# Dense blocks in memory for the adjacency pieces, x and the small parameters

**Trace summary.** How to read it: one execution, slowest core, us unless ns; L and a number is a source line. 1 busy time by engine, 2 the same in 40 slices (tenths; PEclk the granted TensorE clock), 3 DMA queues, 4 the chain that set the end, 5 groups by cost and what they waited for, 6 DMA issues and landing times.

```text
span 235.4 us, 3246 instructions; the slowest of 8 cores (221.8 to 235.4 us)
## 1 busy us (share of the span) xinstructions
PE 185.3 (79%) x920; PEld 121.6 (52%) x920; DVE 149.9 (64%) x447; ACT 127.9 (54%) x326; POOL 91.8 (39%) x128
## 2 busy tenths in 40 slices
PE   0000754798959989999999798959999977999974
PEld 0000321345543555444545566758689657678974
DVE  0111361557655768407946999995829998776983
ACT  2121232366764496144897599763469772497321
POOL 8200310111112337020064145481348794469762
PEclk9999999799995999999999999975559997799999
DMA  4988999999999800000020002000002100020103
GB/s 52 178 175 235 207 249 206 286 246 373 284 261 329 237 12 1 3 0 0 0 45 3 1 0 46 3 0 0 0 3 46 45 1 3 1 45 0 49 0 91
DMA packets 14770, 21.85 MB, mean 93 GB/s; under 512 B 2848, under 2 KB 8224, under 8 KB 14752
## 3 DMA queue, kind: packets, MB, share of 16 engines
q1 hardware_dynamic: 14752, 21.65, 36.0%
HBM read 19.55 MB, written 1.05 MB: 87 GB/s over the span
## 4 chain that ended last, share of the span: by engine, by line
PE 37%; DVE 22%; DMA 22%; issue 7%; SPq 6%; ACT 3%; POOL 1%; POOLq 0%; DVEq 0%; ACTq 0%
DMA work<-in_adj_t 22%; PE bank L1199 7%; PE bank L1233 6%; PE bank L1293 3%; DVE graph L923 3%; SPq L287 3%; PE bank L1349 2%; DVE graph L973 2%; DVE Mx L953 2%; PE bank L1246 2%; PE bank L1355 2%; PE bank L1350 2%; PE bank L1352 2%; DVE state L964 2%; DVE xdtb L937 2%
## 5 line engine op out<-in xcount | busy, mean ns | idle before, releaser
L1199 PE MATMUL bank<-graph,xd 128*128 128x512 f32 x80 | 43.6, 691 | 7.0 <-DVE xd L785 7.0
L759 DVE TENSOR_TENSOR graph<-graph,work 128x512 f32<-128x512 f32 (+7 forms) x26 | 22.0, 849 | 36.0 <-DMA work<-in_adj_t 36.0
L513 ACT ACTIVATE graph<-graph 128x512 f32<-128x512 f32 (+7 forms) x26 | 19.9, 766 | 41.1 <-DVE graph L759 41.1
L1213 PE MATMUL bank<-ident,graph 128*128 128x128 f32 x120 | 15.9, 277 | 30.5 <-ACT graph L513 30.5
L351 POOL TENSOR_TENSOR rsd<-deg,half 128x1 f32<-128x1 f32 x16 | 9.6, 597 | 67.5 <-DVE deg L772 67.5
L1213 PEld LDWEIGHTS bank<-ident,graph 128*128 128x128 f32 x120 | 13.4, 141 | 37.9 <-issue 26.1
L923 DVE SCALAR_TENSOR_TENSOR graph<-graph,cw 128x512 f32<-128x512 f32 x36 | 30.1, 840 | 0.5 <-ACT graph L574 0.3
L1199 PEld LDWEIGHTS bank<-graph,xd 128*128 128x128 f32 x80 | 16.9, 224 | 25.6 <-issue 21.1
L1293 PE MATMUL bank<-xnT,w_in 128*128 128x512 f32 x40 | 23.8, 685 | 0.0
L523 ACT ACTIVATE graph<-bank 128x512 f32<-128x512 f32 (+3 forms) x36 | 18.6, 527 | 8.1 <-PE bank L1213 8.0
L1233 PE MATMUL bank<-graph,xd 128*128 128x512 f32 x48 | 22.4, 598 | 0.0
(11 more groups left out here) (113 smaller groups left out, 391.5 us busy)
## 6 DMA issues: line engine op xcount, KB each, us to landing
graph<-in_adj SPq DMA_DIRECT2D x5, 448.0 KB, 10.2
work<-in_adj_t SPq DMA_DIRECT2D x5, 448.0 KB, 12.3
graph<-in_adj SPq DMA_DIRECT2D x5, 384.0 KB, 11.1
work<-in_adj_t SPq DMA_DIRECT2D x5, 384.0 KB, 12.4
graph<-in_adj SPq DMA_DIRECT2D x5, 320.0 KB, 8.0
work<-in_adj_t SPq DMA_DIRECT2D x5, 320.0 KB, 9.9
graph<-in_adj SPq DMA_DIRECT2D x6, 256.0 KB, 8.1
work<-in_adj_t SPq DMA_DIRECT2D x6, 256.0 KB, 8.9
```

The source lines that it names most:

```text
L513: a_.activation(cols, cols, ACT.Relu, accum_out=rsp[:, j, slot:slot + 1]).then_inc(relu_done, 1)
L759: v_.tensor_tensor(cols, cols, at[n % RING][:, 0:(b - a) * P], ALU.add).then_inc(added, 1)
L1199: ins = t_.matmul(p_lap[q][:, :], xd[:, k, :], S_[:, k, q * LT:(q + 1) * LT], start=(k == 0), stop=(k == KT - 1))
L1213: ins = t_.transpose(p_mir[m % 4][:, (i - i0) * P:(i - i0 + 1) * P], S_[:, i, k * P:(k + 1) * P], ident[:, :])
```

**Timings so far.**

- time, median of 3 runs: 235.51 us (234.69 to 238.46)
- profiled execution: 235.4 us (span of core 6, the slowest)
- spans of the 8 cores: 221.8 (core 0) to 235.4 us
- mean granted clock of the cores: 0.905 to 0.946
- PE, DVE, ACT, POOL busy: 79%, 64%, 54%, 39%
- HBM read: 19.55 MB

**Task.**

```python
# graph layer
h = layernorm(x)
A_norm = relu((adj + adj.T) * 0.5)
d = rsqrt(A_norm.sum(1))
x = x + relu((I - d[:, None] * A_norm * d[None, :]) @ (h @ gnn_W))
# Mamba-2 block, 4 heads of 64, state 64, chunks of 128
z, xBC, dt = split(layernorm(x) @ W_in)
xBC = silu(conv4(xBC) + conv_b);  dt = softplus(dt + dt_bias)
Y = chunked_scan(xBC, dt, -exp(A_log)) + xh * D
Y = rmsnorm(Y * silu(z)) * norm_w
x = x + (Y @ W_out) @ W_lin + b_lin
```

**Modification.** The host cuts `adj` and `adj.T` into the same 26 pieces and stores each as one dense block, so that a load reads 128 x columns x 4 bytes that lie together (before: 128 rows, 8 KB apart). x is stored by partition, so that a part of it is one run of bytes per partition (before: 512 B per row). `W_out_t`, `W_lin` and `norm_w` become one block with one load, the other eight parameters another, each already spread over 128 partitions. Places, order and ring in SBUF stay. One wait for `wc_mm` becomes one for `wc_done`, since `norm_w` now lies in a buffer that is written again later.

```diff
+PIECE_AT = [0]
+for _j, _a, _b in PIECES:
+    PIECE_AT.append(PIECE_AT[-1] + (_b - _a) * P * P)
+EARLY = {"W_out_t": DI, "W_lin": F, "norm_w": 2}
+LATE = {"W_in": 2 * DI + 2 * DS + H, "gnn_W": F, "conv_w": 3 * TAPS, "conv_b": 3, "D": 2, "dt_bias": H, "A_log": H, "b_lin": F}
...
-                    sp.dma_start(x1[:, part, :], x_rows[:, part, :]).then_inc(x_in[i], 16)
-                rows, cols = slice(j * P, (j + 1) * P), slice(a * P, b * P)
-                sp.dma_start(S_[:, j, cols], adj[rows, cols]).then_inc(piece_in[n], 16)
+                    sp.dma_start(x1[:, part, :], x[:, part, :]).then_inc(x_in[i], 16)
+                cols, take = slice(a * P, b * P), slice(PIECE_AT[n], PIECE_AT[n + 1])
+                sp.dma_start(S_[:, j, cols], adj[take].rearrange("(p c) -> p c", p=P)).then_inc(piece_in[n], 16)
                 wait(sp, added, n - RING + 1)
-                sp.dma_start(at[n % RING][:, 0:(b - a) * P], adj_t[rows, cols]).then_inc(piece_in[n], 16)
+                sp.dma_start(at[n % RING][:, 0:(b - a) * P], adj_t[take].rearrange("(p c) -> p c", p=P)).then_inc(piece_in[n], 16)
                 if n == WC_IN_AT:
-                    for dst, src in [(woT..., W_out_t...), (wl, W_lin), (nwc[:, :], norm_w...)]:
-                        sp.dma_start(dst, src, allow_slow_non_contiguous=True).then_inc(wc_in, 16)
+                    sp.dma_start(w_early, early).then_inc(wc_in, 16)
                 if n == SMALL_AT:
...
-                    for dst, src in small:
-                        sp.dma_start(dst, src, allow_slow_non_contiguous=True).then_inc(w_landed, 16)
+                    sp.dma_start(w_late[:, :], late).then_inc(w_landed, 16)
...
-            act.wait_ge(w_landed, 16 * 9)
+            act.wait_ge(w_landed, 16)
...
-                    act.wait_ge(wc_mm, 1)
+                    act.wait_ge(wc_done, 1)
...
+    def pieces(a):
+        cut = (a[j * P:(j + 1) * P, i0 * P:i1 * P] for j, i0, i1 in PIECES)
+        return _np.concatenate([c.reshape(-1) for c in cut])
...
+    xs = [_np.ascontiguousarray(w["x"][c].reshape(KT, P, F).transpose(1, 0, 2)) for c in range(CORES)]
```

More of the change, by code:

```diff
@@ L44 @@
 PROMPT = 8
+SPRAY = 16
 ATANH = [2.0000000078777487, 0.6666631593508168, 0.4002485372344133, 0.2796141883517147, 0.2817465726146668]
@@ L56, with columns @@
 PIECE_MAX = max(b - a for _, a, b in PIECES) * P
+PIECE_AT = [0]
[3 more added lines that the diff above has]
+LATE = {"W_in": 2 * DI + 2 * DS + H, "gnn_W": F, "conv_w": 3 * TAPS, "conv_b": 3, "D": 2, "dt_bias": H, "A_log": H, "b_lin": F}
+def columns(of):
+    return {name: (sum(list(of.values())[:n]), sum(list(of.values())[:n + 1])) for n, name in enumerate(of)}
 RING = 5
@@ L121, in over, with gnn_mamba @@
     return a.to_broadcast(shape)
-def gnn_mamba(nc, x, adj, adj_t, gnn_W, W_in, conv_w, conv_b, dt_bias, A_log, D, norm_w, W_out_t, W_lin, b_lin, out):
+def gnn_mamba(nc, x, adj, adj_t, early, late, out):
     with ExitStack() as ctx:
@@ L161, in gnn_mamba, with late_of @@
         state = sb("state", [P, 2, 2, P])
-        w_in = sb("w_in", [P, 2 * DI + 2 * DS + H])
-        w_gnn = sb("w_gnn", [P, F])
+        w_late = sb("w_late", [P, sum(LATE.values())])
+        def late_of(name):
+            a, b = columns(LATE)[name]
+            return w_late[:, a:b]
+        w_in, w_gnn = late_of("W_in"), late_of("gnn_W")
         wc = sb("wc", [P, 2, F])
-        woT, wl = xnT[:, 0, 0:DI], xnT[:, 0, DI:DI + F]
+        w_early = xnT[:, 0, 0:sum(EARLY.values())]
+        woT, wl, nwc = (w_early[:, a:b] for a, b in columns(EARLY).values())
         ident = sb("ident", [P, P])
@@ L171, in gnn_mamba @@
         minus = sb("minus", [48, 16, HD], BF16)
[L172 to L177, removed]
+        cw = late_of("conv_w").rearrange("p (j k) -> p j k", j=3)
+        cb_, dcol, dtb, blin = late_of("conv_b"), late_of("D"), late_of("dt_bias"), late_of("b_lin")
+        aexp = late_of("A_log")
         aneg = sb("aneg", [P, H])
-        blin = sb("blin", [P, F])
         half = sb("half", [P, 16])
@@ L278, in _ @@
         def _(sp):
-            x_rows = x.rearrange("(t p) f -> p t f", p=P)
             for n, (j, a, b) in enumerate(PIECES):
@@ L284, in _ @@
                     part = slice(j, X_CUT[i + 1])
-                    sp.dma_start(x1[:, part, :], x_rows[:, part, :]).then_inc(x_in[i], 16)
-                rows, cols = slice(j * P, (j + 1) * P), slice(a * P, b * P)
-                sp.dma_start(S_[:, j, cols], adj[rows, cols]).then_inc(piece_in[n], 16)
+                    sp.dma_start(x1[:, part, :], x[:, part, :]).then_inc(x_in[i], 16)
+                cols, take = slice(a * P, b * P), slice(PIECE_AT[n], PIECE_AT[n + 1])
+                sp.dma_start(S_[:, j, cols], adj[take].rearrange("(p c) -> p c", p=P)).then_inc(piece_in[n], 16)
                 wait(sp, added, n - RING + 1)
-                sp.dma_start(at[n % RING][:, 0:(b - a) * P], adj_t[rows, cols]).then_inc(piece_in[n], 16)
+                sp.dma_start(at[n % RING][:, 0:(b - a) * P], adj_t[take].rearrange("(p c) -> p c", p=P)).then_inc(piece_in[n], 16)
                 if n == WC_IN_AT:
-                    for dst, src in [(woT.rearrange("p (j c) -> p j c", j=2), W_out_t.rearrange("k (j c) -> k j c", j=2)),
-                                     (wl, W_lin), (nwc[:, :], norm_w.rearrange("(j c) -> c j", c=P))]:
-                        sp.dma_start(dst, src, allow_slow_non_contiguous=True).then_inc(wc_in, 16)
+                    sp.dma_start(w_early, early).then_inc(wc_in, 16)
                 if n == SMALL_AT:
[L295 to L305, removed]
-                    for dst, src in small:
-                        sp.dma_start(dst, src, allow_slow_non_contiguous=True).then_inc(w_landed, 16)
+                    sp.dma_start(w_late[:, :], late).then_inc(w_landed, 16)
             def store(t):
@@ L1222, in _ @@
                     wc_slot = m
-                    pe.wait_ge(wc_in, 16 * 3)
+                    pe.wait_ge(wc_in, 16)
                     wait(pe, mir_done, m - 3)
@@ L1241, in gnn_weights @@
                 if f == 0:
-                    pe.wait_ge(w_landed, 16 * 9)
+                    pe.wait_ge(w_landed, 16)
                     pe.wait_ge(mir_done, len(ORDER))
@@ L1516, in _ @@
             output(5)
-_INS = ["x", "adj", "adj_t", "L0_gnn_W", "L0_ffn_W_in", "L0_ffn_conv_w", "L0_ffn_conv_b", "L0_ffn_dt_bias", "L0_ffn_A_log",
-        "L0_ffn_D", "L0_ffn_norm_w", "L0_ffn_W_out_t", "L0_ffn_W_lin", "L0_ffn_b_lin"]
+_INS = ["x", "adj", "adj_t", "early", "late"]
 def kernel(**inputs):
@@ L1529, with per_channel @@
     nc = _bacc.Bacc("TRN2", target_bir_lowering=False, num_devices=1)
-    given = {name: _np.asarray(a) for name, a in inputs.items()}
-    given["adj_t"] = given["adj"].T
-    given["L0_ffn_W_out_t"] = given["L0_ffn_W_out"].T
+    w = {name.replace("L0_ffn_", "").replace("L0_", ""): _np.asarray(a) for name, a in inputs.items()}
+    def pieces(a):
+        cut = (a[j * P:(j + 1) * P, i0 * P:i1 * P] for j, i0, i1 in PIECES)
+        return _np.concatenate([c.reshape(-1) for c in cut])
+    def per_channel(a, of):
+        return a.reshape(of, P, -1).transpose(1, 0, 2).reshape(P, -1)
+    laid = {
+        "W_out_t": w["W_out"].T, "W_lin": w["W_lin"], "norm_w": per_channel(w["norm_w"], 2),
+        "W_in": w["W_in"], "gnn_W": w["gnn_W"], "conv_w": per_channel(w["conv_w"], 3), "conv_b": per_channel(w["conv_b"], 3),
+        "D": _np.repeat(w["D"].reshape(2, 2).T, HD, axis=0),
+    }
+    for name in ("dt_bias", "A_log", "b_lin"):
+        laid[name] = _np.broadcast_to(w[name], (P, w[name].size))
+    given = {
+        "adj": pieces(w["adj"]), "adj_t": pieces(w["adj"].T),
+        "early": _np.concatenate([laid[name] for name in EARLY], axis=1),
+        "late": _np.concatenate([laid[name] for name in LATE], axis=1),
+    }
+    xs = [_np.ascontiguousarray(w["x"][c].reshape(KT, P, F).transpose(1, 0, 2)) for c in range(CORES)]
+    given["x"] = xs[0]
     shared, args = {}, []
@@ L1535 @@
         a = _np.ascontiguousarray(given[name])
-        shape = (N, F) if name == "x" else a.shape
         shared[f"in_{name}"] = a
-        args.append(nc.dram_tensor(f"in_{name}", shape, _mybir.dt.from_np(a.dtype), kind="ExternalInput").ap())
+        args.append(nc.dram_tensor(f"in_{name}", a.shape, _mybir.dt.from_np(a.dtype), kind="ExternalInput").ap())
     o = nc.dram_tensor("out", (N, F), F32, kind="ExternalOutput").ap()
     gnn_mamba(nc, *args, o)
-    maps = [{**shared, "in_x": _np.ascontiguousarray(given["x"][c])} for c in range(CORES)]
+    maps = [{**shared, "in_x": xs[c]} for c in range(CORES)]
     r = _run(nc, maps, core_ids=list(range(CORES)))
```

**Effect.** The kernel now needs 6.2% less time.

The kernel takes 220.9 us (median of 6 runs, 220.31 to 223.26) where the kernel before took 237.5 us (6 runs, 234.69 to 240.29; the 235.5 us shown ahead were the first three of them): 0.9375 of the time, 95% interval 0.931 to 0.944. The profiled execution took 220.6 us, with a span of 219.0 us on core 1, the slowest. The cores now lie between 213.1 and 219.0 us.

A forecast was written before the change was run, and what follows sets the result against it. The prediction took adjacency loading to bound the kernel up to about 80 us. About 5 us from dense addresses and 1 us from short packets gave 235.5 - 6 = 229.5 us, range 219 to 236.

The forecast's parts named there:

- what bounds the stage: Up to about 80 us the kernel waits for the adjacency; transfers of transposed pieces take 51 us, 21.7% of the span.
- a microsecond of it is worth at least one at the end: Core 6 loads 7 us longer than core 0, which ends 13.6 us earlier, so saved loading time reaches the end.
- the slow cores: Cores like core 6, at 223 GB/s against core 0's 280 (24 to 36 us), held back by something shared, likely memory.
- what dense addresses are worth: In adjacency loading, dense addresses instead of rows 8 KB apart save 3.5 us of loading, about 5 us at the end.
- about half way to core 0: In adjacency loading, dense addresses bring the slow cores about half way to core 0: 3.5 us of loading.
- The 1 us given to the short packets: Loading x and small parameters in a few hundred longer packets saves 1 us, since 512 B packets are cheap.
- The late parameters: The second parameter block, first needed near 96 us: its nine transfers becoming one should give nothing.
- the rate is set per packet, or by eight cores together whatever the addresses: Rival on the loading rate: only the 1 us from short packets stays, about 234.5 us.
- eight cores collide on equal dense blocks: Rival, strongest way to slower: cores meet on the same memory and load 5% slower, some 4 us, for 240 us.

**Why the prediction was right in its way, and its gain too small.**

- **The main cause.** The kernel waited for its adjacency because of the addresses at which that lay. The kernel before read it in rows 8 KB apart, in turn from two arrays of 16 MiB each, at the same offset in both. Read so, the loading stage got 236 GB/s per core between 12 and 36 us, and VectorE waited 26.6 to 37.2 us for pieces, depending on the core. With dense pieces it got 319 GB/s, a wait of 18.3 to 22.1 us, 220.9 us instead of 237.5. With the adjacency alone dense the kernel took 223.7 us; with x and the parameters alone 235.1 us, where the kernel before took 236.5.
- **It is the pattern, and not that a read is one run of bytes.** With rows still 8 KB apart, both arrays in one tensor, the kernel took 233.8 us with the arrays 16 MiB apart, and 226.4 us with 136 unused rows put between them. That is the one pair in which the program itself sets the distance; where separate arrays lie, no run records. Their sizes fit, though: with rows not dense, two arrays of 16 or 32 MiB were slow (236.5 to 239.2 and 233.0 us), two of 17, 17.06 or 24 MiB were faster (226.7, 228.2 and 225.3 us). Dense pieces in arrays of 16 MiB took 224.3 us, so arrays of that size are not slow by themselves: rows apart seem to be needed as well.
- **Right: what bounds the stage, and that its time reaches the end.** The prediction held that loading sets the pace up to about 80 us and that a microsecond of it is worth at least one at the end. VectorE began the last addition of two pieces at 87.0 us on the slowest core before and at 71.5 us on the slowest core after, 15.5 us earlier, and the span is 16.4 us shorter.
- **Right: the slow cores were held back by the addresses in memory, not by their packets.** It forecast that dense addresses would help with the packets of the adjacency unchanged. With 14770 packets, as before, and dense pieces the rate was 309 GB/s; with 11153 packets and rows as before it was 243.
- **Only half named: what was wrong with the addresses.** The prediction spoke of rows 8 KB apart and of dense blocks, and gave no reason why the first should be slow. With rows still 8 KB apart and 136 unused rows behind each array the kernel took 228.2 us (0.950 of the time), so most of the gain did not need dense blocks. How the two arrays lie to each other does not occur in the prediction; that dense blocks undid this too was, as far as the prediction argues, luck.
- **Mis-sized: what dense addresses are worth.** The forecast had the slow cores come about half way to core 0, the fastest, for 3.5 us of loading and 5 us at the end. With all parts of the change together the slowest cores gained 15.5 us and 16.4 us. The forecast took core 0 for the rate that reading has when nothing holds it back, and halved the way to it. Core 0 was held back too: between 24 and 36 us it went from 280 to 314 GB/s, and all eight cores now begin their last addition between 70.6 and 72.2 us, where before it was 76.5 us on core 0 and 80.3 to 87.3 us on the others. The likeliest time, 229.5 us, was 8.6 us too high: 6 us were to come off, and 16.6 us did.
- **Small terms.** The 1 us given to the short packets of x and the parameters is not contradicted: 0.9375 with the whole change and 0.949 with the adjacency alone differ by some 3 us, but their intervals overlap. The late parameters gained nothing by being one load, as forecast: on the slowest core of before they were all issued by 83 us and TensorE first used them at 96.2 us; after, they were issued at 62.2 us, landed 5.2 us later, and were first used at 80.7 us.
- **The rivals.** That the rate is set per packet, or by eight cores together whatever the addresses (234.5 us), fell with the adjacency alone dense, its packets unchanged: 223.7 us, and 309 GB/s instead of 236 in the mean of all eight cores. That eight cores collide on equal dense blocks (240 us) fell with the result itself: all eight cores now read about alike, 297 to 351 GB/s between 24 and 36 us, where they read 210 to 280.

The Trainium skill, page "DMA: Bandwidth & Descriptors", section "Latency and other measured facts", warns of rows in memory a large power of two apart, with measured losses from a distance of 512 KiB up, and advises some KiB of padding per row or contiguous tiles. This case agrees that dense tiles help (223.7 us with the adjacency dense). Rows with 512 bytes or 4 KB of padding were faster too (226.7 and 225.3 us), but the padding also made the arrays larger and so presumably moved the second one, and larger arrays without padding of rows were worth about as much (228.2 us), so that no run here tests the advice on padding by itself. What differs is that rows 8 KB apart, far below 512 KiB, lost already, in company with a second array 16 MiB away (233.8 us, and 226.4 with that array moved). The page marks its own mechanism as an inference.

What stays open is what exactly meets in the memory, and whether the streams of two cores meet as those of one core do: one tensor with the arrays still 16 MiB apart already took 233.8 us instead of 237.5, and rows 16384 bytes apart, in arrays of 32 MiB, took 233.0 us, where crowding that grows with the distance between rows would have made it longer than before. Dense pieces in one tensor exactly 16 MiB apart, and wider rows with the second array kept at that distance, were not run; they would tell whether both conditions are needed. The last step from 224 to 226 us, which other placements reach, to 221 us is not taken apart either, and the intervals of the nearest two (the adjacency alone dense, 0.949, and dense pieces in arrays of 16 MiB, 0.942) overlap that of the whole change.

**What to carry to other kernels.**

When a loading stage shows busy DMA engines at a rate that differs from core to core or climbs during the stage, suspect the addresses before the packets, and do not take the fastest core for the ceiling. Two large arrays read in step were slow here with rows 8 KB apart and 16 MiB from one to the other (233.8 us), and faster with 17.06 MiB (226.4 us): some unused rows between such arrays are a cheap test, and dense pieces helped most where the host may lay out the data (220.9 us). Before crediting contiguity, run the control that moves the array and keeps its rows.

**What was not expected of the hardware.**

136 unused rows (1.06 MiB) between two arrays, of which no instruction reads a byte, were worth 7.4 us in the medians (233.8 to 226.4 us) and about 6 us by the ratios (0.979 to 0.953). The DMA engines count as fully busy at 223 GB/s as at 330. The Trainium skill, page "HBM Reference", section "Specifications (TRN2)", gives about 358 GB/s as a core's share when both cores of a memory domain read. The rate after, 319 GB/s in the mean, lies below that; single stretches of a core lie above it (362 GB/s in one slice of 5.5 us after, 363 in a 12 us window of core 0 with the unused rows between the arrays), so the figure fits as a mean and is no ceiling for one core.

With the higher rate the cores also became more alike: in the profiled executions their spans lay between 221.8 and 235.4 us before and lie between 213.1 and 219.0 us after.
